# Graph softmax layer: scans cut up and moved, key changes inside the fetch loop, more rows looked up by TensorE

### Which function is being tuned?

```python
edge_index = jnp.stack([src, dst])
...
def _L2_gnn_ref(x, edge_index, beta, W1, b1, W2, b2):
    dst = edge_index[0]          # key of the softmax: the kernel's src array
    src = edge_index[1]          # row that is fetched: the kernel's dst array
    edge_msg = relu(x[src]) + 1e-7
    m = segment_max(beta * edge_msg, dst); e = exp(beta * edge_msg - m[dst])
    alpha = e / segment_sum(e, dst)[dst]
    h = segment_sum(edge_msg * alpha, dst)
    return relu(h @ W1 + b1) @ W2 + b2

def _L3_gnn_ref(feat, eps, edge_src, edge_dst):
    return (1.0 + eps) * feat + segment_sum(feat[edge_src], edge_dst)
```

### What does the change do?

- `L2_GROUPS`: 11 groups are looked up by TensorE in place of 9, so 15 are fetched (240 fetches in place of 272). `L3_CHUNKS`: 4 chunks in place of 3 (288 fetches in place of 320).
- The groups of the softmax layer are taken from the last to the first (`group_at`), and are turned as `turned_at` says. The key changes no longer precede the lookups: one group's runs behind each of the first 26 units.
- The first backward scan is 13 pieces of 1,024 columns; a piece runs behind a unit where its groups are kept (`scans_at`), the rest after the last unit. The backward pass comes first, then its full second pass, then the full first forward pass.
- The second forward scan is cut into 104 pieces of 128 columns in the weights loop: VectorE scans a slice straight into `max_ring`, where GpSimd copied it before.

```diff
-L2_GROUPS = range(1, 26, 3)
-L3_CHUNKS = (10, 11, 12)
+L2_GROUPS = (1, 3, 6, 8, 11, 13, 16, 18, 21, 23, 25)
+L3_CHUNKS = (9, 10, 11, 12)
...
+        def turned_at(u):
+
+            n, q = L2_UNITS[u]
+            first = L2_GROUPS[L2_GROUPS.index(n) - 1] + 1 if n != L2_GROUPS[0] else 0
+            ready = list(range(first, n)) + [n]
+            return {1: ready[:-1][:1], 2: ready[:-1][1:], 3: ready[-1:]}.get(q, [])
+
+        def scans_at(u):
+
+            kept = len([n for v in range(u) for n in turned_at(v)])
+            k = u - NQ - 1
+            return [k] if 0 <= k < NQ // (2 * G) - 1 and 2 * k + 2 <= kept else []
...
-            pool.wait_ge(s.max_ready, 1)
-
-            def max_inputs(i):
-                for h in range(2):
-                    g = pair(i, h)
-                    st.wait(s.max_turned, g - 1)
-                    pool.tensor_copy(max_ring[h], top_max[:, bass.ds(i * 2 * P + h * P, P)])\
-                        .then_inc(s.max_ring_full, 1)
-
-            st.rounds(NQ // 2, max_inputs)
...
-            pe.wait_ge(s.k_used, NQ // G)
             find_quads(LOOK2, 0, quad_oh2, xp2)
-            for u, (n, q) in enumerate(L2_UNITS):
+            for u in range(len(L2_UNITS)):
+                if u < NQ // G:
+                    turn_keys(u)
+                if u == NQ // G:
+                    for n in range(2):
+                        shift_chunks(n)
                 if u + 1 < len(L2_UNITS):
                     find_quads(LOOK2, u + 1, quad_oh2, xp2)
-                if q == 1:
-                    turn_messages(n - 1)
-                if q == 3:
+                for n in turned_at(u):
                     turn_messages(n)
-                    if n + 1 < NQ // G:
-                        turn_messages(n + 1)
...
+            def back_scan(k):
+
+                dve.wait_ge(s.m_kept, 2 * k + 2)
+                of = group_cols(2 * k, 2)
+                values, changes = top_max[:, of][:, ::-1], differs[:, of.start + 1:of.stop + 1][:, ::-1]
+                link(dve.tensor_tensor_scan(values, changes, values, top_max[:, of.stop:of.stop + 1] if k else -BIG,
+                                            ALU.add, ALU.max))
...
-                if q == 3:
-                    make_messages(n)
-                    if n + 1 < NQ // G:
-                        fetched_messages(n + 1)
+                for m in turned_at(u):
+                    if m == n:
+                        make_messages(n)
+                    else:
+                        fetched_messages(m)
+                if u < NQ // G:
+                    key_changes(u)
+                if u == NQ // G:
+                    change_costs()
+                for k in scans_at(u):
+                    back_scan(k)
+                    scanned.append(k)
             dve.wait_ge(s.m_kept, NQ // G)
             dve.wait_ge(s.x_kept, NQ // G)
...
-            running_max(differs[:, 0:SEG], top_max, top_max[:, SEG - 1:SEG], edge_up)
-
-            running_max(differs[:, 1:SEG + 1][:, ::-1], top_max[:, ::-1], top_max[:, 0:1], edge_dn)
+            carry_over(top_max[:, 0:1], edge_dn)
+            back = top_max[:, ::-1]
+            link(dve.tensor_tensor_scan(back, differs[:, 1:SEG + 1][:, ::-1], back, carry, ALU.add, ALU.max))
+            link(dve.tensor_tensor_scan(top_max, differs[:, 0:SEG], top_max, -BIG, ALU.add, ALU.max))
+            carry_over(top_max[:, SEG - 1:SEG], edge_up)
+            link(cp(max_ring[1][:, P - 1:P], carry))
             dve.sem_inc(s.max_ready, 1)
...
+            def scan_max(i, h):
+                g = pair(i, h)
+                st.wait(s.max_turned, g - 1)
+                st.wait(s.max_ring_full, g)
+                of = bass.ds(i * 2 * P + h * P, P)
+                dve.tensor_tensor_scan(max_ring[h], differs[:, of], top_max[:, of], max_ring[1 - h][:, P - 1:P],
+                                       ALU.add, ALU.max).then_inc(s.max_ring_full, 1)
...
             def weights(i, last=False):
                 for h in range(2):
                     g = pair(i, h)
                     q = i * 2 + h
+                    if not last:
+                        scan_max(i + 1, h)
                     if not (last and h == 1):
                         below_max(g + 1, q + 1, 1 - h)
```

More of the change, by code:

```diff
@@ L76 @@
 N_WEIGHTS, N_ZERO = 27, 20
-SHIFTS = [("up", "klast"), ("down", "kfirst")] + [("up", "fend")] * 3 + [("down", "fend")] * 3
+SHIFTS = [("up", "klast"), ("down", "kfirst")] + [("down", "fend")] * 3 + [("up", "fend")] * 3
 MSG_EPS = 1e-7
@@ L481, in build_gnn @@
         in_quad3 = mat(take3(FCH * QH), QH)
+        top[0] = turning
         k_ring = [take(G * P) for _ in range(2)]
+        assert top[0] <= turning + 2 * G * P
         top[0] = turning
@@ L571, in fetched_before, with group_at, group_cols @@
             return len([m for m in range(n) if m not in L2_GROUPS])
+        def group_at(n):
+            return NQ // G - 1 - n
+        def group_cols(n, m=1):
+            return slice((group_at(n) - m + 1) * G * P, (group_at(n) + 1) * G * P)
+        def turned_at(u):
[7 more added lines that the diff above has]
+            return [k] if 0 <= k < NQ // (2 * G) - 1 and 2 * k + 2 <= kept else []
         POOL_GROUPS = [n for n in range(NQ // G) if n not in L2_GROUPS]
@@ L722, in _ @@
                 for c in range(4):
-                    at = 2 * TS + c * NQ + n * G
+                    at = 2 * TS + c * NQ + group_at(n) * G
                     sp.dma_start(keys2[l % 2][:, c, :, :].rearrange("p u n -> p (u n)"),
@@ L867, in _ @@
                 for j in range(4 * G):
-                    t = j % 4 * NQ + g * G + j // 4
+                    t = j % 4 * NQ + group_at(g) * G + j // 4
                     pool.indirect_dma_start(fetch2[h][:, j * D:(j + 1) * D], None, x2_dram,
@@ L1042, in _, with spread_keys, keep_messages @@
             root()
[L1044 to L1054, removed]
+            def spread_keys(u):
+                if u >= 2:
+                    act.wait_ge(s.k_turned, u - 1)
+                of = rec.rearrange("p (c q) f -> p q c f", c=4)[:, u * G:(u + 1) * G, :, 1]
+                act.copy(k_ring[u % 2].rearrange("p (q c f) -> p q c f", c=4, f=D),
+                         of.unsqueeze(3).to_broadcast([P, G, 4, D])).then_inc(s.k_ring_full, 1)
+            def keep_messages(n):
                 act.wait_ge(s.m_ring_full, n + 1)
-                act.copy(xs.rearrange("p (c q) f -> p q c f", c=4)[:, n * G:(n + 1) * G, :, :],
+                act.copy(xs.rearrange("p (c q) f -> p q c f", c=4)[:, group_at(n) * G:(group_at(n) + 1) * G, :, :],
                          group_rows(n).rearrange("p (q c f) -> p q c f", c=4, f=D)).then_inc(s.x_kept, 1)
                 act.wait_ge(s.m_turned, n + 1)
-                act.activation(top_max[:, n * G * P:(n + 1) * G * P], bank(n % 2), ACT.Copy, scale=beta_c[:, 0:1])\
+                act.activation(top_max[:, group_cols(n)], bank(n % 2), ACT.Copy, scale=beta_c[:, 0:1])\
                     .then_inc(s.m_kept, 1)
+            spread_keys(0)
+            for u in range(len(L2_UNITS)):
+                if u + 1 < NQ // G:
+                    spread_keys(u + 1)
+                for n in turned_at(u):
+                    keep_messages(n)
             def exponentials(i):
@@ L1440, in _, with turn_keys @@
             added[0] += 2 * RS
[L1443 to L1453, removed]
+            def turn_keys(u):
+                if u >= 2:
+                    pe.wait_ge(s.k_used, u - 1)
+                pe.wait_ge(s.k_ring_full, u + 1)
+                for j in range(G):
+                    last = pe.transpose(bank(4 + u % 2)[:, j * P:(j + 1) * P], k_ring[u % 2][:, j * P:(j + 1) * P], ident)
+                last.then_inc(s.k_turned, 1)
             def shift_chunks(n):
@@ L1461, in shift_chunks @@
                           skip_group_check=True).then_inc(s.shift_out, 1)
-            for n in range(2):
-                shift_chunks(n)
             def find_quads(base, u, one_hots, parts):
@@ L2124, in _, with key_changes @@
             link(dve.memset(krow, 0.0))
[L2126 to L2141, removed]
+            def key_changes(u):
+                dve.wait_ge(s.k_turned, u + 1)
+                cp(krow[:, 1:G * P + 1], bank(4 + u % 2)).then_inc(s.k_used, 1)
+                dve.wait_ge(s.k_used, u + 1)
+                if u == 0:
+                    link(cp(kfirst, krow[:, 1:2]))
+                link(tt(differs[:, u * G * P:(u + 1) * G * P], krow[:, 1:G * P + 1], krow[:, 0:G * P], ALU.not_equal))
+                link(cp(krow[:, 0:1], krow[:, G * P:G * P + 1]))
             shifts = [0]
@@ L2148, in shift, with edge_keys, change_costs @@
                 link(cp(to, bank(4)[:, shifts[0] - 1:shifts[0]]))
[L2151 to L2163, removed]
+            def edge_keys():
+                link(cp(klast, krow[:, 0:1]))
+                shift(shifted)
+                link(tt(edge_up, kfirst, shifted, ALU.not_equal))
```

(43 more changed lines are left out.)

### Where does the old version spend its time?

How to read it: one execution, slowest core, us unless ns; L and a number is a source line. 1 busy time by engine, 2 the same in 40 slices (tenths; PEclk the granted TensorE clock), 3 DMA queues, 4 the chain that set the end, 5 groups by cost and what they waited for, 6 DMA issues and landing times.

```text
span 4596.6 us, 57201 instructions
## 1 busy us (share of the span) xinstructions
PE 2789.7 (61%) x16142; PEld 2196.7 (48%) x16143; DVE 3014.0 (66%) x5756; ACT 929.7 (20%) x1630; POOL 2813.2 (61%) x2755
## 2 busy tenths in 40 slices
PE   5995122666657774987766545443466508866666
PEld 3885011543334332986333344443355406656656
DVE  7778946756657775988767599996643494443233
ACT  0221010014435552655434200000110101110000
POOL 7678778877776565766444177777277501117775
PEclk9766556977777886555555555555587755556665
DMA  3000002016556768888999477776011100001100
GB/s 108 5 3 2 2 3 50 11 20 237 217 193 253 276 268 312 300 288 283 403 417 418 169 225 215 214 214 156 20 29 23 15 0 0 0 14 22 22 13 13
DMA packets 193856, 624.28 MB, mean 136 GB/s; under 512 B 82844, under 2 KB 109976, under 8 KB 180600
## 3 DMA queue, kind: packets, MB, share of 16 engines
q0 software_dynamic: 118112, 317.76, 23.1%
q1 hardware_dynamic: 75544, 304.00, 17.2%
HBM read 357.64 MB, written 263.95 MB: 135 GB/s over the span
## 4 chain that ended last, share of the span: by engine, by line
POOL 37%; DVE 20%; issue 16%; PE 14%; DMA 9%; ACT 3%; POOLq 1%; DVEq 0%; SPq 0%; ACTq 0%
POOL rec_dram L802 9%; DMA arena<-z_dram,arena 9%; POOL arena L775 7%; POOL arena L887 7%; POOL arena L869 5%; PE psum L1523 4%; POOL msg_dram L818 3%; POOL arena L832 3%; DVE arena L2211 2%; DVE psum L1946 2%; DVE arena L1946 2%; POOL arena L845 2%; PE psum L1312 2%; DVE arena L1963 2%; PE psum L1195 2%
## 5 line engine op out<-in xcount | busy, mean ns | idle before, releaser
L832 POOL DMA_INDIRECT arena<-z_dram,arena x416 | 432.2, 1039 | 351.5 <-DVE arena L1984 151.4
L845 POOL DMA_INDIRECT arena<-z_dram,arena x416 | 434.4, 1044 | 231.0 <-issue 135.2
L775 POOL DMA_INDIRECT arena<-in_x_dram,arena x392 | 447.8, 1142 | 119.4 <-issue 119.4
L802 POOL DMA_INDIRECT rec_dram<-arena x392 | 428.7, 1094 | 140.1 <-issue 127.1
L818 POOL DMA_INDIRECT msg_dram<-arena x392 | 398.4, 1016 | 127.0 <-issue 118.2
L887 POOL DMA_INDIRECT arena<-x_dram,arena x320 | 344.1, 1075 | 158.7 <-issue 97.2
L869 POOL DMA_INDIRECT arena<-x_dram,arena x272 | 275.3, 1012 | 165.2 <-issue 85.1
L1429 PE MATMUL psum<-arena 128*128 128x32 f32 x832 | 188.1, 402 | 295.0 <-DVE arena L1958 295.0
L1474 PE MATMUL psum<-arena 128*128 128x224 bf16 x2880 | 333.9, 284 | 32.3 <-DVE arena L2111 25.7
L1810 DVE TENSOR_TENSOR arena<-arena 128x512 f32<-128x512 f32 (+1 forms) x251 | 227.6, 910 | 186.6 <-PE psum L1557 183.4
L1474 PEld LDWEIGHTS psum<-arena 128*128 128x128 bf16 x2880 | 304.9, 107 | 63.0 <-DVE arena L2111 32.6
(11 more groups left out here) (300 smaller groups left out, 6562.3 us busy)
## 6 DMA issues: line engine op xcount, KB each, us to landing
z_dram<-arena SPq DMA_DIRECT2D x100, 1600.0 KB
z_dram<-arena SPq DMA_DIRECT2D x100, 800.0 KB, 15.1
arena<-key_dram SPq DMA_DIRECT2D x58, 512.0 KB, 5.4
arena<-z_dram,arena POOLq DMA_INDIRECT x832
arena<-x_dram,arena POOLq DMA_INDIRECT x592, 2.4
msg_dram<-arena SPq DMA_DIRECT2D x17, 416.0 KB, 5.0
arena<-msg_dram SPq DMA_DIRECT2D x1, 7072.0 KB, 21.1
arena<-in_x_dram,arena POOLq DMA_INDIRECT x392, 2.5
```

The source lines that it names most:

```text
L775: pool.indirect_dma_start(xr[c % XR][:, t, 0:D], None, x, bass.IndirectOffsetOnAxis(key_s[:, c * CH + t:c * CH + t + 1], 0), bounds_check= ...
L802: pool.indirect_dma_start(rec_dram, bass.IndirectOffsetOnAxis(row_i[SRC][:, c:c + 1], 0), recs[:, c, :], None).then_inc(s.rec_sent, 16)
L832: pool.indirect_dma_start(g_ring[r % 2][:, j, :], None, z2_dram, bass.IndirectOffsetOnAxis(idx_of[:, at:at + 1], 0))\
L845: pool.indirect_dma_start(g3_ring[r % 2][:, j, :], None, z3_dram, bass.IndirectOffsetOnAxis(idx_of[:, at:at + 1], 0))\
```

### What were the times without the change?

| | before |
|---|---|
| median of 3 runs | 4589.47 us |
| profiled execution, its span | 4598.37 us, 4596.6 us |
| PE busy | 2789.7 us (61%) |
| DVE busy | 3014.0 us (66%) |
| ACT busy | 929.7 us (20%) |
| POOL busy | 2813.2 us (61%) |
| chain that ended last | POOL 37%, DVE 20%, issue 16%, PE 14%, DMA 9%, ACT 3% |
| of it, L887 and L869 (fetches of the fourth and third layer) | 7% and 5% |
| of it, L1523 (sums in the weights loop), L2211 (scans) | 4%, 2% |
| L869 POOL DMA_INDIRECT x272 | 275.3 us busy, mean 1012 ns |
| L887 POOL DMA_INDIRECT x320 | 344.1 us busy, mean 1075 ns |

### What was expected?

GpSimd's fetches were taken to bound the softmax fetch (narrowly over TensorE) and the last layer, TensorE the weights loop; 83 + 51 - 3 + 41 = 172 us less gave 4417 us, 4390 to 4450 in 8 cases of 10.

### Faster or slower?

The kernel now needs 3.6% less time.

The changed kernel took 4422.01 us (median of 4 runs, 4416.43 to 4434.01), the kernel before 4590.70 us beside it; the ratio is 0.9635, 95% interval 0.9612 to 0.9659, so about 169 us less. The profiled execution took 4416.43 us, its span is 4414.7 us.

A forecast was written before the change was run, and what follows sets the result against it.

The forecast's parts named there:

- The fetch of the softmax layer: Softmax fetch, paced by GpSimd: the 48.52 us stop goes, 32 fewer fetches save another 42 us; 83 us less in sum.
- The 8 us that it kept back for a longer tail: Softmax fetch: 8 us taken back from the saving for a longer tail of units.
- TensorE, feared as the next limit at 290 us: Softmax fetch: TensorE estimated at 290 us against 315 us for GpSimd, so the fetch still sets the end, narrowly.
- The scans: Four serial scans of 27.9 us: first backward shrinks to two pieces (4.3 us), last forward enters the loop; 51 us less.
- The weights loop: TensorE sets the pace; 128-column pieces of about 0.3 us fit VectorE's 1.5 us idle per step; 3 us added for semaphores.
- The way to a slower kernel that the forecast named: Loop scans and two waits put VectorE on TensorE's path, over 1.7 us per step, about 4600 us; slower given 0.02.
- The last layer: GpSimd waits only for its own issue; 32 fewer fetches at 1.38 us save 44 us, less 3 us queue: 41 us less.
- The 3 us for the queue: Last layer: the last chunk's queue costs 3 us of the 44 us saved.

### Why was the prediction right?

The time was forecast at 4417 us, and 4422 was measured. The forecast added up four terms for what the change saves, and they didn't come out equally well: one missed by 26 us, two others made up 14 of them.

**The fetch of the softmax layer, forecast at 83 us less, gave 92.1: the main cause.** The forecast took GpSimd as the engine that sets the pace here, a wait of its that goes, and 32 fetches fewer. Before, GpSimd stood still for 48.52 us when it needed its first buffer again, since that could not be freed until all keys had been compared. With the first lookups ahead of the key work this wait is gone, and 32 tiles fewer are fetched, at 1.34 us each. First to last fetch fell from 408.2 to 319.8 us, 88.4 less, for 48.5 + 42 forecast. Looking up 9 groups again in place of 11 gave 42.8 us of it back between first and last fetch. Putting the key changes ahead again gave back only 18 us of the stretch, with a stop of 14.4: in the changed kernel the key phase is written out and took 43.1 us there in place of 63.6 in the hardware loop, and 7.4 us of work on the edges no longer stand in front of the first release. So the wait went for two reasons, the order and less work and idle time in front of the release, and the forecast had seen only the order. That the written-out form is what shortened the key phase is read from the two programs; no run changed it alone. The 8 us that it kept back for a longer tail were not needed: from the last fetch to the first scan it was 14.8 us, 18.5 before. TensorE, feared as the next limit at 290 us, was busy for 260 in 335 us, its granted clock 0.80 to 0.94 in slices of 50 to 85 us of the fetch, where it had been 0.50 in the key phase and 0.73 to 0.81 behind it.

**The scans, forecast at 51 us less, gave 24.8: the term that was wrong.** The forecast took over from the description that the first backward scan runs under the fetch but for two pieces. It runs there not at all: the condition that places a piece counts from 104 where the lookup units number 44, and all 13 pieces stand behind the fetch, 30.9 us for the 27.9 of the whole scan. The step that failed was reading the rule for the pieces without putting in its numbers. What was gained is the last forward scan alone: with it put back outside the loop the kernel took 4451.1 us and the scans 122.9 us in place of 95.1. With the condition mended, so that 11 pieces run under the fetch, the scans did take 51 us less than before the change, 68.9 for 119.9, but the fetch grew by 13.7 us, since each piece holds up a fetch by 1.3 us. That price was nowhere in the forecast, and the time, 4419.7 us, did not move beyond the scatter of the runs.

**The weights loop, forecast at 3 us more, gave 2.1 less.** The pieces cost 0.48 us each, not the 0.3 by proportion, but VectorE had 1.5 us idle in each step. The way to a slower kernel that the forecast named, scans on TensorE's path, did not come about: without the pieces the same stretch took 334.7 us, with them 335.3. So the 2.1 us are not theirs, and where they come from stays open.

**The last layer, forecast at 41 us less, gave 37.4.** The forecast was 32 fetches fewer at 1.38 us each, or 44, less 3 for a queue behind them. From first to last fetch it was 440.3 us for 320 and 402.6 for 288, 37.7 less. The average of 1.38 us was the wrong price: a fetch that nothing disturbs costs 1.30 us, 42 for the 32, and the rest is a delay by the 52 comparisons that VectorE makes for the sums, 24 us before and 28 after, which does not shrink with the number of fetches. The 3 us for the queue were not needed: from the last fetch to the end it was 31.7 us, 31.4 before. With 3 chunks looked up again in place of 4 the layer took 472.7 us, as before.

The traces hold 156.4 us of gain for these four, 16 less than the forecast of 172. The measured 168.7 us came closer by chance: in the profiled run of the changed kernel the softmax layer started 25.5 us earlier than in that of the kernel before, in front of everything changed, and such a start scatters by 24 us between profiles of like kernels. Measured once more in another session, the same kernel gained 159.6 us (4429.4 against 4589.0). Of the four terms, the fetch and the last layer were right in mechanism and near in size, the loop was right that the pieces fit in idle time, the scans gave half of what was said, and the last 10 us or so were luck.

### What carries over to other kernels?

Put numbers into each rule that decides what runs where, and count in the trace whether it did: a condition that is never true costs nothing visible and gives nothing. A ring of two buffers makes a producer wait for whatever stands in front of its first release, so look at the order in front of that, and at its form: here written-out code did the same key work in two thirds of the time of the hardware loop (43.1 us against 63.6). Work that moves into an engine's idle time is free only if it takes nothing from the engine that sets the pace; the same kind of scan was free beside TensorE's loop, and cost half of what it saved beside GpSimd's fetches. A price per item that is an average over a stage holds the delays by other engines too, and these need not shrink with the number of items.

### What did the runs show of the hardware?

A GpSimd fetch took 1.00 us on its own, 1.7 to 2.9 us when it began during a VectorE scan of 2.3 us, 3.89 beside one multiplication of 3.62 us in bf16, 1.3 when it began during a key comparison of 0.69 us in the written-out key phase, and up to 2.0 when it began during a comparison of 128x1024 values of 1.23 us in the last layer; beside the lookups' product with one input in PSUM it stayed at 1.00. The Trainium skill, "GPSIMD Engine Reference", section 1, Specifications, says that GpSimd's interfaces to SBUF are shared with VectorE, with contention when a VectorE instruction has two SBUF inputs or is in a two-port mode. The traces agree for the scans and the comparisons, which have two inputs in SBUF, and for the product, which has one; that the multiplication is in such a mode no run here shows. The fetch is held, it does not run slower. The 11 fetches that began during a scan, 0.27 to 1.44 us after its start, all ended 0.80 to 0.81 us after its end, however much of it was left; in the eight profiles of this case, those that began 0.07 us or more after the start of a comparison with both inputs in SBUF (0.69 or 1.23 us long) ended 0.86 to 0.88 us after it, unless it had under 0.12 us left. In the changed kernel 12 fetches began less than 0.4 us before such a comparison, and they took at most 1.02 us. So what counts there is the instruction that runs as the fetch begins. The one beside the multiplication is another case: it began 0.15 us before it and ended 0.12 us after.

The part of the program in front of the change, 3215 to 3239 us long in seven profiles of kernels alike up to there, scatters by 24 us. Gains below that are read from stretches of a trace, not from medians of four runs.
